# The first batch of a state-space scan: delta spread over the partitions by TensorE instead of through DRAM, and a new order of the side work

### What does this kernel compute?

```python
# x: 4 sequences of 512 tokens, 256 channels; 16 states per channel
xp = x @ W_x.T                                   # 64 columns for delta, 16 for B, 16 for C
delta = softplus(delta_p @ W_dt.T + b_dt)        # (token, channel)
A_bar = exp(delta[..., None] * A)                # (token, channel, state)
Bx = delta[..., None] * B[:, :, None, :] * x[..., None]
h = A_bar[t] * h + Bx[t]                         # a scan over the tokens
y = (h * C).sum(state) + x * D
x = layernorm(x + y)
x = layernorm(x + moe(x))                        # router, top 2 of 8 experts, and a shared expert
```

### What was edited?

In the first batch, delta no longer goes through DRAM. TensorE spreads it over the partitions with a matrix `sel` of zeros and ones, one group at a time, straight into the PSUM bank in which ScalarE then takes the exponential in place. The first four groups use plain float32 operands. From the fifth on, delta is split into a high and a low part (`xhi`, made by ScalarE, and `xlo`, made by GpSimd), and two matmuls add them up. The first quad of dx is spread in the same way into the work banks, and VectorE multiplies it there by a copy of B (`bb`). The other quads of dx still come through DRAM. Each store of delta or dx to DRAM is issued in four parts of 32 partitions. The initial loads (x of later batches, the shared expert's weights) are issued at other places, and the side work stands at other groups in all batches.

```diff
-TENSOR_AT = {0: ["down0.2", "dp"], 1: ["down0.3", "z0"], 2: ["z1"], 3: ["down1.0"],
-             4: ["turn0", "turn1", "down1.1"], 5: ["down1.2"], 6: ["down1.3"], 11: ["back0", "back1"],
-             14: ["logits", "C", "g0"], 15: ["u0"], 16: ["tokens", "g1"], 17: ["u1"], 18: ["g2"], 19: ["u2"],
-             20: ["ranks", "g3"], 21: ["u3"], 22: ["g4"], 23: ["u4"], 24: ["g5"], 25: ["u5"], 26: ["g6"],
-             27: ["u6"], 28: ["g7"], 29: ["u7", "B"], 30: ["down0.0"], 31: ["down0.1"]}
-SCALAR_AT = {1: ["dp"], 2: ["z0"], 3: ["z1"], 4: ["log"], 9: ["turn0", "turn1"],
-             12: ["back0", "back1"], 13: ["twin"], 15: ["logits", "g0"], 16: ["C"], 17: ["g1"], 19: ["g2"], 20: ["ex"], 21: ["g3"],
-             23: ["g4"], 25: ["g5"], 27: ["g6"], 29: ["g7"]}
-VECTOR_AT = {3: ["down0"], 4: ["turn0", "turn1"], 6: ["delta"], 7: ["down1"], 8: ["dx"], 12: ["back0", "back1"],
-             16: ["u0"], 17: ["tokens", "first"], 18: ["u1", "second"], 20: ["u2", "ex"], 21: ["ranks", "rows"],
-             22: ["u3"], 24: ["u4"], 26: ["u5"], 28: ["u6"], 30: ["u7"]}
-POOL_AT = {5: ["rstd"], 17: ["g0"], 19: ["tok"], 21: ["g2"], 22: ["scatter0"],
-           23: ["scatter1"], 24: ["scatter2"], 25: ["g4"], 26: ["scatter3"], 27: ["scatter4"], 28: ["scatter5"],
-           29: ["g6", "scatter6"], 30: ["scatter7"]}
-
-TENSOR_0 = {10: ["dp"], 11: ["z0", "z1"], 20: ["C"], 29: ["B"]}
-SCALAR_0 = {10: ["dp"], 11: ["z0", "z1"], 15: ["log"], 21: ["C"]}
-VECTOR_0 = {15: ["delta"], 17: ["dx"]}
+TENSOR_AT = {0: ["down0.2", "dp"], 1: ["down0.3", "z0"], 2: ["z1"], 3: ["turn0", "turn1"], 4: ["down1.0"],
+             5: ["down1.1"], 6: ["down1.2"], 7: ["down1.3"], 8: ["back0", "back1"], 10: ["logits"], 11: ["C", "g0"],
+             12: ["tokens", "u0"], 13: ["g1"], 14: ["u1"], 16: ["ranks", "g2"], 17: ["u2"], 18: ["g3"], 19: ["u3"],
+             20: ["g4"], 21: ["u4"], 22: ["g5"], 23: ["u5"], 24: ["g6"], 25: ["u6"], 26: ["g7"], 27: ["u7"],
+             29: ["B", "down0.0"], 30: ["down0.1"]}
+SCALAR_AT = {2: ["dp"], 3: ["z0"], 4: ["z1"], 5: ["log"], 7: ["turn0", "turn1"], 9: ["back0", "back1"], 11: ["twin"],
+             12: ["logits"], 14: ["g0", "C"], 16: ["g1"], 18: ["g2"], 19: ["ex"], 20: ["g3"], 22: ["g4"], 24: ["g5"],
+             26: ["g6"], 28: ["g7"]}
+VECTOR_AT = {3: ["down0"], 4: ["turn0", "turn1"], 7: ["delta"], 8: ["dx"], 9: ["down1"], 10: ["back0", "back1"],
+             14: ["tokens", "first"], 15: ["u0", "second"], 17: ["u1"], 18: ["ranks"], 19: ["u2", "ex"], 20: ["rows"],
+             21: ["u3"], 23: ["u4"], 25: ["u5"], 27: ["u6"], 29: ["u7"]}
+POOL_AT = {5: ["rstd"], 16: ["g0"], 17: ["tok"], 20: ["g2"], 21: ["scatter0"], 22: ["scatter1"], 23: ["scatter2"],
+           24: ["g4"], 25: ["scatter3"], 26: ["scatter4"], 27: ["scatter5"], 28: ["g6", "scatter6"], 29: ["scatter7"]}
+
+TENSOR_0 = {7: ["dp"], 11: ["z0", "z1"], 20: ["C"], 29: ["B"]}
+SCALAR_0 = {9: ["dp"], 12: ["z0"], 13: ["z1"], 14: ["log"], 22: ["C"]}
+VECTOR_0 = {16: ["delta"], 18: ["dx"]}
...
+        rel_0 = at("rel_0", [P, DT, L], F32, epoch + 8 * KB)
+        sel = at("sel", [P, 4, P], F32, epoch + 12 * KB)
+        sel_r = at("sel_r", [P, 4, P], F32R, th_offset + KB)
+        bb = at("bb", [P, L], F32, epoch + 14 * KB)
...
+            def spread(dst, n, parts):
+
+                dt, k, q = n // 16, n // 4 % 4, n % 4
+                r = slice(32 * q, 32 * q + 32)
+                for t, (which, rows) in enumerate(parts):
+                    mm = nc.tensor.matmul(dst[:, :], which[r, k, :], rows[r, dt, :], start=(t == 0),
+                                          stop=(t == len(parts) - 1))
+                return mm
+
+            def expand(n):
+                if n == 0:
+                    pe.wait_ge(first["delta"], 1)
+                elif n == 4 or n == 16:
+                    pe.wait_ge(first_lo, n // 16 + 1)
+                if n >= 3:
+                    pe.wait_ge(scanned, n - 2)
+                parts = [(sel, rel_0)] if n < 4 else [(sel_r, xhi), (sel_r, xlo)]
+                spread(da[n % 3], n, parts).then_inc(expanded, 1)
+
             pe.wait_ge(packed, 16)
             for name in PREP:
                 prep(0, name)
             pe.wait_ge(const_ready, SCAN_ACT)
+            pe.wait_ge(sel_in, 16)
+            expand(0)
+            pe.wait_ge(first["dx"], 1)
+            for q in range(4):
+                w = fill(0, f"x{q}")
+                filled_by(spread(w, q, [(sel, lnt)]), 0, f"x{q}")
+                if q < 2:
+                    expand(q + 1)
             for b in range(NB):
                 if b == 1:
                     pe.wait_ge(const_ready, SETUP_ACT)
                     pe.wait_ge(dconst, SETUP_DVE)
                     pe.wait_ge(down_in, 16)
                 for n in range(NG):
+                    if b == 0 and n > 2:
+                        expand(n)
...
-            prep(0, "C")
+            se.wait_ge(b_ready, 1)
+            act_(bb[:, :], b_p[:, :], ACT.Copy).then_inc(bb_ready, 1)
+
+            act_(ex[:, :], col("alog")[:, 0:TT], ACT.Exp)
             se.wait_ge(dconst, SCAN_DVE)
             for b in range(NB):
                 for n in range(NG):
                     k, q = (NG * b + n) // 4, n % 4
-                    wide_is_in(se, 0, k, q)
-                    if NG * b + n >= 3:
+                    decay = da[(NG * b + n) % 3][:, :]
+                    if b == 0:
+                        se.wait_ge(expanded, n + 1)
+                        delta = decay
+                    else:
+                        wide_is_in(se, 0, k)
                         se.wait_ge(scanned, NG * b + n - 2)
-                    act_(da[(NG * b + n) % 3][:, :], wide[0][k % RING][:, q, :], ACT.Exp,
-                         scale=aneg[:, n:n + 1]).then_inc(decay_ready, 1)
+                        delta = wide[0][k % RING][:, q, :]
+                    act_(decay, delta, ACT.Exp, scale=aneg[:, n:n + 1]).then_inc(decay_ready, 1)
+                    if b + n == 0:
+                        prep(0, "C")
+                        act_(sel_r[:, :, :], sel[:, :, :], ACT.Copy).then_inc(first_hi, 1)
+
+                    if b == 0 and n < DT:
+                        se.wait_ge((first["delta"], delta_ready)[n], 1)
+                        act_(xhi[:, n, :], rel_0[:, n, :], ACT.Copy).then_inc(first_hi, 1)
...
-                for q in range(4) if k == 0 else (None,):
-                    wide_is_in(ve_, 1, k, q)
-                    at_ = wide[1][k % RING][:, :, :] if q is None else wide[1][0][:, q:q + 1, :]
-                    wide_b = b_p[:, :].unsqueeze(1).to_broadcast([P, 4 if q is None else 1, L])
-                    tt(out=at_, in0=at_, in1=wide_b, op=ALU.mult).then_inc(bx_ready, 4 if q is None else 1)
-                    if q is not None:
-                        scan(0, q)
+                wide_is_in(ve_, 1, k)
+                at_ = wide[1][k % RING]
+                wide_b = b_p[:, :].unsqueeze(1).to_broadcast([P, 4, L])
+
+                tt(out=at_[:, :, :], in0=at_[:, :, :], in1=wide_b, op=ALU.mult).then_inc(bx_ready, 8 if k == 1 else 4)
+
+            def drive_first(q):
+
+                ve_.wait_ge(bb_ready, 1)
+                w = filled(ve_, 0, f"x{q}")
+                drained_by(tt(out=wide[1][0][:, q, :], in0=w[:, :], in1=bb[:, :], op=ALU.mult), 0, f"x{q}")
 
             def scan(b, n):
 
                 ve_.wait_ge(decay_ready, NG * b + n + 1)
-                ve_.wait_ge(bx_ready, NG * b + n + 1)
+                if NG * b + n < 4:
+                    drain_of(ve_, 0, f"x{n}")
...
+            for dt in range(DT):
+                po.wait_ge(first_hi, dt + 2)
+                po.tensor_tensor(out=xlo[:, dt, :], in0=rel_0[:, dt, :], in1=xhi[:, dt, :].bitcast(F32),
+                                 op=ALU.subtract).then_inc(first_lo, 1)
...
-            def keep(m, what, half=None):
-
-                src = (rel, lnt)[what]
-                if half == 0:
-                    sp.wait_ge((first["delta"], first["dx"])[what], 1)
+            def rows_to(m, what, dt, done):
+                for q in range(4):
+                    sp.dma_start(dd_d[m, what, dt].rearrange("k c q l -> q (k c) l")[q],
+                                 (rel, lnt)[what][32 * q:32 * q + 32, dt, :]).then_inc(done, 16)
+
+            def keep(m, what):
+
+                sp.wait_ge((delta_ready, dx_ready)[what], m + 1)
+                for dt in range(DT):
+                    rows_to(m, what, dt, kept[what])
+
+            def load_wide(k, what):
+
+                b, c = divmod(k, NQ)
+                if b == 0 and c < 4:
+                    sp.wait_ge(first_kept, 64)
                 else:
-                    sp.wait_ge((delta_ready, dx_ready)[what], m + 1)
-                for dt in range(DT) if half is None else (half,):
-                    done = first_kept[what] if half == 0 else kept[what]
-                    sp.dma_start(dd_d[m, what, dt].rearrange("k c q l -> q (k c) l"), src[:, dt, :]).then_inc(done, 16)
-
```

(141 more changed lines are left out.)

### Where does the old version spend its time?

One profiled execution on the slowest core, in us unless ns is written; L12 is line 12 of the kernel. 1 busy time (PEld: TensorE's weight loads), 2 busy tenths in 40 slices (PEclk: granted clock), 3 DMA queues, 4 the chain that ended last, 5 costly groups with the idle time before them and its releaser, 6 DMA issues. The chain is left out here.

```text
span 697.2 us, 7916 instructions
## 1 busy us (share of the span) xinstructions
PE 475.8 (68%) x2062; PEld 329.4 (47%) x2062; DVE 437.5 (63%) x577; ACT 252.9 (36%) x424; POOL 296.5 (43%) x254
## 2 busy tenths in 40 slices
PE   5014022524868849478576888999999999999930
PEld 1001000111434534245343566787888888888820
DVE  0147099689799897999999963883333333333304
ACT  3313154354433554332543334542322223222203
POOL 0025057457358665478655840601332322323223
PEclk9999555665898977997886989999999999999985
DMA  2494998799999799789997266462333333333236
GB/s 62 130 291 159 286 234 255 190 225 232 249 224 240 177 242 239 200 193 233 241 275 182 69 262 235 123 196 38 54 49 52 54 54 52 49 53 47 32 54 209
DMA packets 41354, 112.31 MB, mean 161 GB/s; under 512 B 9424, under 2 KB 25808, under 8 KB 32080
## 3 DMA queue, kind: packets, MB, share of 16 engines
q1 hardware_dynamic: 34160, 102.46, 56.4%
q0 software_dynamic: 7152, 9.34, 8.5%
HBM read 94.06 MB, written 19.05 MB: 162 GB/s over the span
## 5 line engine op out<-in xcount | busy, mean ns | idle before, releaser
L1153 POOL TENSOR_TENSOR hc<-h,cc 128x512 f32<-128x512 f32 x128 | 167.7, 1323 | 185.2 <-DVE h L820 176.7
L820 DVE TENSOR_TENSOR_SCAN h<-bank,wide_dx 128x512 f32<-128x512 f32 x128 | 151.3, 1211 | 9.8 <-ACT bank L700 6.4
L1170 POOL DMA_INDIRECT acc_rows<-ob,lst x39 | 60.4, 1548 | 162.3 <-ACT ob L762 156.5
L700 ACT ACTIVATE bank<-wide_delta,aneg 128x512 f32<-128x512 f32 x128 | 86.6, 690 | 110.0 <-DVE h L820 80.1
L566 PE MATMUL bank<-w,xbT 128*128 x468 | 117.3, 400 | 1.7 <-DVE xbT L1046 1.0
L457 PE MATMUL bank<-hc,pack 128*32 128x512 f32 x256 | 44.1, 769 | 91.7 <-POOL hc L1153 74.9
L810 DVE TENSOR_TENSOR wide_dx<-wide_dx,bank 128x2048 f32<-128x2048 f32 (+1 forms) x35 | 73.0, 2085 | 51.8 <-DMA wide_dx<-delta_rows 51.8
L566 PEld LDWEIGHTS bank<-w,xbT 128*128 128x128 f32 x468 | 85.0, 188 | 18.6 <-issue 2.2
L586 PE MATMUL bank<-w,aT 128*128 x312 | 73.8, 379 | 1.7 <-DVE aT L1062 1.7
L1056 DVE TENSOR_TENSOR ab<-bank,sg 128x512 f32<-128x512 f32 x39 | 26.9, 691 | 74.7 <-PE bank L566 71.3
L518 PE MATMUL bank<-wd,act 128*128 128x256 f32 x256 | 67.1, 420 | 9.1 <-DVE gh L922 4.4
(11 more groups left out here) (132 smaller groups left out, 557.1 us busy)
## 6 DMA issues: line engine op xcount, KB each, us to landing
wide_delta<-delta_rows SPq DMA_DIRECT2D x31, 1024.0 KB, 15.5
wide_dx<-delta_rows SPq DMA_DIRECT2D x31, 1024.0 KB, 16.2
w<-in_w SPq DMA_DIRECT2D x6, 1024.0 KB, 10.7
xb<-slots SPq DMA_DIRECT2D x39, 128.0 KB, 2.1
w_raw<-in_w SPq DMA_DIRECT2D x8, 512.0 KB, 5.0
xT<-in_xT SPq DMA_DIRECT2D x4, 512.0 KB, 5.5
delta_rows<-rel SPq DMA_DIRECT2D x8, 256.0 KB
delta_rows<-lnt SPq DMA_DIRECT2D x8, 256.0 KB
```

The lines of the kernel that those rows point to most:

```text
L700: act_(da[(NG * b + n) % 3][:, :], wide[0][k % RING][:, q, :], ACT.Exp, scale=aneg[:, n:n + 1]).then_inc(decay_ready, 1)
L820: nc.vector.tensor_tensor_scan(out=h[:, n % 4, :], data0=da[(NG * b + n) % 3][:, :], data1=wide[1][(NG * b + n) // 4 % RING][:, n % 4, :], ...
L1153: po.tensor_tensor(out=hc[:, n % 8, :], in0=h[:, n % 4, :], in1=cc[:, b % 2, :], op=ALU.mult).then_inc(hc_ready, 1)
L1170: po.indirect_dma_start(out=acc_d, in_=ob[:, i % 2, :], in_offset=None, compute_op=ALU.add, out_offset=bass.IndirectOffsetOnAxis(ap=lst[:, ...
```

### What were the times without the change?

| | |
|---|---|
| median of the runs | 699.65 us |
| profiled execution, its time | 699.05 us |
| profiled execution, its span | 697.2 us |
| PE busy | 475.8 us (68%) |
| DVE busy | 437.5 us (63%) |
| ACT busy | 252.9 us (36%) |
| POOL busy | 296.5 us (43%) |
| first scan starts | 36.6 us |
| last scan starts | 402.6 us |

### What did the forecast say?

Transfers, not an engine, were taken to bound the first batch. The terms 13 + 21.5 + 2.7 - 3 - 2 gave about 32 us, and the new order maybe 3 more, for 665 us, range 653 to 681.

### Faster or slower?

New time over old: 0.9385, so faster.

The changed kernel takes 657.06 us (median of four runs, 650.8 to 658.61), and the kernel before, beside it, 699.47 us. The ratio is 0.9385, with a 95% interval from 0.9311 to 0.9459. The profiled execution took 658.61 us, with a span of 656.3 us (697.2 before).

What follows compares the result with a forecast made beforehand.

Steps and rivals of the forecast that it cites:

- the transfers of the first batch that TensorE's spread takes away: First batch: eight transfers of 1024 KB taken out, an estimated 35 us of transfer time at 240 GB/s.
- The earlier first scan: Start of the first batch: first scan near 23.5 us instead of 36.58 us, worth 13 us.
- The wait of 21.57 us at one quad: Later in the first batch: VectorE's 21.57 us wait should go almost whole, 21.5 us in the sum.
- The wait at the second quad: First batch: about 5 of 7.71 us stay, since this quad's dx still makes its round trip through DRAM.
- The hand-over to the second batch: End of first batch: the wait should grow by 2 to 4 us, with loads of x right before it.
- TensorE in the chain of every group: First batch: TensorE's side work, the next batch's projection waiting for x, may hold a spread back, costing 2 us.
- The later batches: Batches behind the first: VectorE is the limit, so little should move; the new order may give 3 us.
- The strongest way to the other side: Spreads held behind side work at many groups, later batches slower too: gain eaten, 703 us; chance of slower 0.03.

### Why was the prediction right, with several terms mis-sized?

The forecast was 665 us, within 653 to 681, as the first batch is bound by transfers and the change takes eight of 1024 KB out of it. The kernel measured 657.06 us. The main cause was named rightly: **the transfers of the first batch that TensorE's spread takes away.** With everything of the change but the spread by TensorE, the kernel took 685.82 us, so the spread is worth 28.8 of the 42.4 us. With seven transfers of 1024 KB put back into the changed kernel, unused, it took 680.21 us, 23.1 us more, and the DMA engines were busy for 0.98 of the first batch (0.85 without them). Most of the rest is the stores in four parts: alone in the kernel before they gave 688.84 us, 10.6 us less, and taken out of the changed kernel they cost 7.8 us. The new places of the loads alone gave nothing (703.38 us), and the new order of side work in the later batches about 1 us, which the intervals can't tell from none (658.11 us with the old order). The new order in the first batch was not tried by itself; with the new places of the loads and the order of the later batches it is worth the 3.0 us between 688.84 and 685.82.

How much of this is the bytes, and how much the order in which the loads are issued, stays open. In the kernel before, the DMA share of the first batch was 0.86 and fell to 0.40 and 0.26 from 51 to 64 us, while SyncE issued three loads of x, each only when the one before had landed, with the next quad's loads behind them. That is part of the wait of 21.57 us that follows. The forecast named these loads as standing between the quads, but not that each of them waits for the one before.

Term by term:

- **The earlier first scan**, forecast 13 us, measured 10.8 (36.58 to 25.78 us). The size missed because a spreading matmul was taken as 1 us. The trace has each of its two passes in plain float32 at 1.06 us, and TensorE spreads delta's first group ahead of dx's. VectorE had made dx at 21.68 us and multiplied it at 24.99 us, and not at the forecast's 22.1. (The forecast's own terms, 21.1 + 1 + 0.69, make 22.8 us and not the 23.5 it used, which hid 0.7 us of the miss.)
- **The wait of 21.57 us at one quad** was forecast to go almost whole, and it did. With the loads of x and weights moved and the delta transfers kept, it came back in parts, 12.02 us of them at the hand-over.
- **The wait at the second quad**: 5 of its 7.71 us were forecast to stay, since this quad's dx still goes through DRAM. None did. The step failed because it kept the price of the round trip as it was, with all that stood ahead of it. In the kernel before, the load of this dx went out at 33.91 us, behind the loads of delta for two quads and of dx for one; after the change it goes out first, at 24.77 us. With the transfers put back, one of them ahead of it, 3.75 us of wait stood there again. The forecast also overlooked that the diff cuts the store into four parts, so that the first load goes out 3.1 us after the store (21.71 to 24.77 us) and not 6.2 us (20.37 to 26.59). That is the smaller part: with one-part stores in the changed kernel the wait was 1.18 us.
- **The hand-over to the second batch** was forecast to cost 2 to 4 us more, with the loads of x right before it; it cost 3.31 us less, as no wait is left. The loads of x there do cost something, but only where the transfers are already late. They hold SyncE for 5.43 us in the changed kernel without a wait of VectorE; for 14.69 us with one-part stores, with a wait of 3.99 us; for 20.04 us with the transfers put back, with 8.71 us.
- **TensorE in the chain of every group**, forecast at 2 us: VectorE waits 11.2 us in the first batch for exponentials. Of these, 0.75, 2.69 and 2.69 us come behind late spreads, one behind the next batch's projection on TensorE and one behind its two softplus inputs. The other 5.1 us come behind ScalarE's own side work, 4.09 us of them behind the 4.8 us of the softplus, with table loads of 1.28 us before and after the logarithm. This is the largest wrong size. Before the change no matmul stood ahead of an exponential, and the softplus cost VectorE 0.82 us. With everything of the change but the spread, the softplus stood at the same group (64.54 to 69.29 us) and held VectorE nowhere. So its 4.09 us came with the spread. That ScalarE, fed late, has no finished exponentials in hand when the softplus begins is a reading of the timelines that no run tested.
- **The later batches**: 3 us forecast, 5.2 us measured to the last scan, less 0.9 us at the end. In one trace each, the kernels with the old order took 264.1 to 266.6 us from the second batch's start to the last scan, and those with the new order 260.8 to 262.7, and the two that differ in nothing else are 2.7 us apart, so the order carries about half. The stores in four parts took 2.5 us off with the old order (266.6 to 264.1) and nothing with the new one (261.2 us with one part, 261.4 with four).

The terms add up: 10.8 + 34.7 us of waits for transfers (7.71 + 21.57 + 2.07 + 3.31) - 11.2 + 0.8 us of the old wait for the logarithm + 1.6 us that is left over, of other VectorE time = 36.7 us up to the second batch, then 5.2 - 0.9. That the forecast was as near as 8 us is partly luck, as two misses stood against each other: 9 us too little for TensorE's and ScalarE's holds, and some 13 us too little for the waits that went (5 at the second quad, 2.07 not counted, 3 and 3.31 at the hand-over). It wasn't right in each size. The strongest way to the other side, holds of the spread so many that they eat the gain, showed in kind but at a quarter of the gain. What the holds could give back was not tried.

### What carries over to other kernels?

Where an engine waits for transfers through a stage, count the bytes: an idle TensorE that makes the repeated copies on the chip pays, and moving the same loads about did not here. Look also for stretches in which the DMA share drops although loads are due (0.26 to 0.40 here): a queue that waits for one load to land holds all that stand behind it. Look at the outermost dimension of every store and load: with a dimension of 4 outermost, stores of 256 KB moved at 51 GB/s, and cutting them by hand into four gave back 10.6 us. And when a wait for transfers goes, ask on which engine the next wait will be, and what side work stands before it there.

### What did the runs show of the hardware that was not expected?

A store of 128 partitions of 2 KB each, whose DRAM side is laid out as 4 by 32 rows, showed a DMA share of 0.22 at 51 GB/s with no loads under way (0.22 at 53 GB/s in the changed kernel with one-part stores, from 22 to 26 us). Four stores of 32 partitions in its place showed 0.59 at 143 GB/s over 2 us. The windows of the one-part kernels are what that rests on:

```profile
22.00:26.00 4.00, 3.79 (x10) 1.34 (x5) 1.92 (x3) 3.43 (x8) 0.94 (x1) 1.00 0.22 53
```

The Trainium skill, "DMA: Bandwidth & Descriptors", section "Why a DMA increments its semaphore by 16 and not by 1", states how many of the 16 engines a transfer uses: the largest number up to 16 that divides the slowest dimension of both access patterns. By that rule 4 and 128 make 4 engines, a quarter of the 16, and 32 and 32 make 16. The trace agrees, with 0.22 against 0.25 for the one-part store and more than a quarter, 0.59, for the four; which engines were used it does not show.

The store's form may also cost the loads around it, but the runs do not agree on that. In the kernel before, the median time from issue to landing of the 1024 KB loads of delta was 15.5 us, and with the stores in four parts alone it was 12.0 us:

```profile
wide_delta<-delta_rows SPq DMA_DIRECT2D x31, 1024.0 KB, 12.0
```

In the changed kernel the same median was 11.4 us with one-part stores and 11.9 us with four, so there the loads lost nothing by them.
